# A decoder's opening stage: mask multiplied into the context tiles, null key as a row of the projection's weights

## The edit

The mask now comes as bytes, one row of 6656, broadcast over the 97 partitions of the context tiles. VectorE multiplies each loaded context chunk (97 rows, the last a row of ones) by it into a second buffer, `ctx_real`, from which the second layer's keys and values are projected. ScalarE first turns the last partition's row of the mask into its complement, in four pieces, and the null key stands as a 97th row of the key weights, so a masked column yields the null key from the product itself. The null key is normalised with all others; the separate addition, the multiplier `kmul` and the preparation of the null key go. Root, limit and product are one instruction on VectorE. Loaded context tiles have three buffers.

```diff
-        wkv1 = sb("wkv1", [CTX, 1024])
+        wkv1 = sb("wkv1", [CTX + 1, 1024])
+        real = sb("real", [CTX + 1, KVP], U8)
-        ctx_in = [sb(f"ctx_in{s}", [CTX + 1, 256]) for s in range(2)]
+        ctx_in = [sb(f"ctx_in{s}", [CTX + 1, 256]) for s in range(3)]
+        ctx_real = [sb(f"ctx_real{s}", [CTX + 1, 256]) for s in range(2)]
...
+        INVERT_AT = {at: slice(1664 * b, 1664 * b + 1664) for b, at in enumerate((0, 6, 19, 32))}
...
+                sp.dma_start(real[:], d.real_keys.partition_broadcast(CTX + 1)).then_inc(got_real, 16)
-                for s in range(2):
+                for s in range(3):
                     sp.dma_start(ctx_in[s][0:CTX, :], d.ctxT[:, 256 * s:256 * s + 256]).then_inc(got_ctx[s], 16)
                 for dst, src in ((ident[:], d.ident), (k.mhalf[:], d.mhalf), (bk0[:], d.bk0),
-                                 (mask_u8[:], d.mask_keys), (null[:], d.null_k.partition_broadcast(P)),
                                  (null_v[:], d.null_v)):
...
-                    if n + 2 < KV_CHUNKS:
-                        sp.dma_start(ctx_in[s][0:CTX, :], d.ctxT[:, 256 * (n + 2):256 * (n + 2) + 256])\
-                            .then_inc(got_ctx[s], 16)
+                    if n + 3 < KV_CHUNKS:
+                        sp.dma_start(ctx_in[n % 3][0:CTX, :], d.ctxT[:, 256 * (n + 3):256 * (n + 3) + 256])\
+                            .then_inc(got_ctx[n % 3], 16)
...
GpSimd
-                    e.wait_ge(null_sum, 1)
-                    finish(G.tensor_tensor(nroot[:], nsum[:], mhalf[:, 0:8], ALU.pow), null_root)
...
-                            need(e, scaled, tick)
+                            need(e, kn_done, tick)
                             finish(G.tensor_tensor(kroot[:], ksum[:], mhalf[:, 0:8], ALU.pow), rooted)
...
ScalarE
+                def invert(tick):
+
+                    row = real[CTX:CTX + 1, INVERT_AT[tick]]
+                    ACTIVATE(row, row, ACT.Copy, scale=-1.0, bias=1.0).then_inc(inverted, 1)
+
                 def context():
+                    e.wait_ge(got_real, 16)
+                    invert(0)
                     e.wait_ge(load_c, 16 * LOADS_C)
-                    e.wait_ge(masked, 1)
                     e.wait_ge(consts, CONSTS + 2)
                     for tick in range(TICKS):
+                        if tick and tick in INVERT_AT:
+                            invert(tick)
...
-                            ACTIVATE(v1_out[s][:, j, :], psV[:], ACT.Copy, scale=mask[:, t:t + 1]).then_inc(v1_done, 1)
+                            ACTIVATE(v1_out[s][:, j, :], psV[:], ACT.Copy).then_inc(v1_done, 1)
...
TensorE
-                            rows = ctx_in[t // 2 % 2][0:CTX, P * (t % 2):P * (t % 2) + P]
-                            e.wait_ge(got_ctx[t // 2 % 2], 16 * (t // 4 + 1))
+                            rows = ctx_real[t // 2 % 2][:, P * (t % 2):P * (t % 2) + P]
+                            e.wait_ge(masked, t // 2 + 1)
                             need(e, kn_done, t - 1)
...
-                            e.wait_ge(nulled, t + 1)
+                            e.wait_ge(kn_done, t + 1)
                             need(e, lo_done, t)
                             for h in range(4):
-                                ins = T.transpose(psT[:, h, :], kn2[:, t % 2, P * h:P * h + P], ident[:])
+                                ins = T.transpose(psT[:, h, :], kn[:, t % 2, P * h:P * h + P], ident[:])
...
VectorE
-                    e.wait_ge(load_c, 16 * LOADS_C)
-                    V.tensor_copy(mask[:], mask_u8[:]).then_inc(masked, 1)
-                    nullb = null[:].rearrange("p h f -> p (h f)")
-                    V.tensor_tensor(kn[:], nullb, nullb, ALU.mult).then_inc(null_done, 1)
-                    e.wait_ge(masked, 1)
-                    V.tensor_scalar(unmask[:], mask[:], -1.0, 1.0, ALU.mult, ALU.add).then_inc(masked, 1)
-                    e.wait_ge(null_done, 1)
-                    V.tensor_reduce(nsum[:], kn[:].rearrange("p (h f) -> p h f", h=8), AX.X, ALU.add).then_inc(null_sum, 1)
+                    def mask_chunk(n):
+                        if n in (0, 6, 13, 19):
+                            e.wait_ge(inverted, (0, 6, 13, 19).index(n) + 1)
+                        e.wait_ge(got_ctx[n % 3], 16 * (n // 3 + 1))
+                        need(e, v1_mm, 2 * n - 2)
+                        V.tensor_tensor(ctx_real[n % 2][:], ctx_in[n % 3][:], real[:, 256 * n:256 * n + 256], ALU.mult)\
+                            .then_inc(masked, 1)
+
+                    e.wait_ge(consts, CONSTS)
+                    mask_chunk(0)
                     for tick in range(TICKS):
-                        t = tick - 2
-                        if t == 0:
...
-                        if 0 <= t < KVT:
-                            e.wait_ge(kn_done, t + 1)
-                            need(e, k1_tr, t - 1)
-                            V.scalar_tensor_tensor(kn2[:, t % 2, :], nullb, unmask[:, t:t + 1], kn[:], ALU.mult, ALU.add)\
-                                .then_inc(nulled, 1)
                         yield
...
                             e.wait_ge(rooted, t + 1)
-                            need(e, kn_done, t)
-                            V.tensor_scalar(kmul[:], kroot[:], 1e12, mask[:, t:t + 1], ALU.min, ALU.mult).then_inc(scaled, 1)
-                            e.wait_ge(scaled, t + 1)
-                            need(e, nulled, t)
-                            V.tensor_tensor(kn[:].rearrange("p (h f) -> p h f", h=8),
-                                            psK[:, t % 2, :].rearrange("p (h f) -> p h f", h=8),
-                                            kmul[:].unsqueeze(2).to_broadcast([P, 8, 64]), ALU.mult).then_inc(kn_done, 1)
+                            need(e, k1_tr, t - 1)
+                            V.scalar_tensor_tensor(kn[:, t % 2, :].rearrange("p (h f) -> p h f", h=8),
+                                                   kroot[:].unsqueeze(2).to_broadcast([P, 8, 64]), 1e12,
+                                                   psK[:, t % 2, :].rearrange("p (h f) -> p h f", h=8),
+                                                   ALU.min, ALU.mult).then_inc(kn_done, 1)
                         yield
...
+                            if t % 2 == 0 and t // 2 + 1 < KV_CHUNKS:
+                                mask_chunk(t // 2 + 1)
                         yield
```

More of the change, by code:

```diff
@@ L127, in opening_stage @@
         wk0, wv0 = sb("wk0", [CTX, P]), sb("wv0", [CTX + 1, P])
-        wkv1 = sb("wkv1", [CTX, 1024])
+        wkv1 = sb("wkv1", [CTX + 1, 1024])
         bk0 = sb("bk0", [P, 1])
[L130 to L133, removed]
+        real = sb("real", [CTX + 1, KVP], U8)
         null_v = sb("null_v", [1, 8, 64])
         zeros = sb("zeros", [P, 256])
-        ctx_in = [sb(f"ctx_in{s}", [CTX + 1, 256]) for s in range(2)]
+        ctx_in = [sb(f"ctx_in{s}", [CTX + 1, 256]) for s in range(3)]
+        ctx_real = [sb(f"ctx_real{s}", [CTX + 1, 256]) for s in range(2)]
         ksq = sb("ksq", [P, 512])
-        ksum, kroot, kmul = sb("ksum", [P, 8]), sb("kroot", [P, 8]), sb("kmul", [P, 8])
-        kn, kn2 = sb("kn", [P, 512]), sb("kn2", [P, 2, 512])
+        ksum, kroot = sb("ksum", [P, 8]), sb("kroot", [P, 8])
+        kn = sb("kn", [P, 2, 512])
         kf, kr = sb("kf", [P, P]), sb("kr", [P, P])
@@ L180, in opening_stage @@
         load_c, consts, patched = sem("load_c"), sem("consts"), sem("patched")
-        got_ctx = [sem(f"got_ctx{s}") for s in range(2)]
+        got_ctx = [sem(f"got_ctx{s}") for s in range(3)]
         k1_mm, v1_mm, first_mm, k1_tr = [sem(n) for n in ("k1_mm", "v1_mm", "first_mm", "k1_tr")]
@@ L184, in opening_stage @@
             sem(n) for n in ("squared", "v1_done", "v0_done", "k0_done", "hi_done")]
-        masked, null_sum, null_root, null_done = [sem(n) for n in ("masked", "null_sum", "null_root", "null_done")]
-        summed, rooted, scaled, kn_done, nulled, lo_done, k0_split, split = [
-            sem(n) for n in ("summed", "rooted", "scaled", "kn_done", "nulled", "lo_done", "k0_split", "split")]
+        got_real, inverted, masked = sem("got_real"), sem("inverted"), sem("masked")
+        summed, rooted, kn_done, lo_done, k0_split, split = [
+            sem(n) for n in ("summed", "rooted", "kn_done", "lo_done", "k0_split", "split")]
         st_k0, st_v0, st_v1, st_k1 = [[sem(f"{n}{s}") for s in range(2)] for n in ("st_k0_", "st_v0_", "st_v1_", "st_k1_")]
@@ L203, in opening_stage @@
         s_wsq, s_wtot, s_wnew, s_wT, s_fast = sem("wsq"), sem("wtot"), sem("wnew"), sem("wT"), sem("fast")
-        LOADS_C, LOADS = 9, 7
-        CONSTS = 7
+        LOADS_C, LOADS = 7, 7
+        CONSTS = 8
+        INVERT_AT = {at: slice(1664 * b, 1664 * b + 1664) for b, at in enumerate((0, 6, 19, 32))}
         KV_CHUNKS = KVT // 2
@@ L462, in context @@
                             e.wait_ge(v1_done, t + 1)
-                            rows = ctx_in[t // 2 % 2][:, P * (t % 2):P * (t % 2) + P]
```

(26 more changed lines are left out.)

## The computation

```python
kv = einsum('bmd,de->bme', context, Wkv)          # 96 -> 1024
k, v = split(kv, 2, axis=-1)                      # 8 heads of 64 each
nk, nv = null_kv[0], null_kv[1]                   # one further key and value, the same for all heads
k, v = concatenate([nk, k]), concatenate([nv, v])
k = l2norm(k) * k_scale                           # l2norm: t / max(|t|, 1e-12), by head
sim = where(mask, q @ k, -max)                    # the null key is never masked
out = softmax(sim) @ v
```

## The kernel as it stood

| | us |
|---|---|
| median of 3 runs | 2906.21 (2903.73 to 2909.77) |
| profiled execution | 2900.46, span 2898.4 |
| TensorE busy in the span | 2435.3 (84%) |
| VectorE busy | 2152.0 (74%) |
| ScalarE busy | 1537.2 (53%) |
| GpSimd busy | 326.5 (11%) |
| last instruction of the opening stage's VectorE work starts | 355.34 |
| first VectorE instruction of the next stage starts | 369.80 |

### Its profile

The page is one execution under the profiler, slowest core; times in us unless marked ns, Lnnn a source line. Parts: engine busy times, 40 slices in busy tenths (PEclk is TensorE's granted clock), DMA queues, the critical chain, the costliest instruction groups (busy, mean ns, idle before and its releaser), DMA issues. The chain is left out here.

```text
span 2898.4 us, 35688 instructions
## 1 busy us (share of the span) xinstructions
PE 2435.3 (84%) x10348; PEld 897.3 (31%) x10348; DVE 2152.0 (74%) x3175; ACT 1537.2 (53%) x1848; POOL 326.5 (11%) x334
## 2 busy tenths in 40 slices
PE   6888725799999978999457479999999999995897
PEld 3555401122222213444112213333333333332343
DVE  6777658899999014444488689999999999966665
ACT  4544427576767963333243357666676666652111
POOL 5656620000000000000045000000000000000000
PEclk7989855899999988999779669999999999997999
DMA  3433479000000115776100512113113110112000
GB/s 95 134 112 127 149 113 118 21 24 24 26 24 24 31 30 156 191 192 186 25 0 0 124 45 68 29 42 88 30 30 94 35 30 28 32 35 102 0 0 7
DMA packets 186315, 189.78 MB, mean 65 GB/s; under 512 B 18286, under 2 KB 158259, under 8 KB 184909
## 3 DMA queue, kind: packets, MB, share of 16 engines
q1 hardware_dynamic: 186185, 188.10, 25.0%
HBM read 143.14 MB, written 41.42 MB: 64 GB/s over the span
## 5 line engine op out<-in xcount | busy, mean ns | idle before, releaser
L2415 DVE TENSOR_TENSOR y_acc<-y_acc,y_probs 128x1024 f32<-128x1024 f32 x408 | 496.3, 1216 | 34.0 <-ACT y_probs L2111 23.7
L2111 ACT ACTIVATE y_probs<-y_E,y_mask_bias 128x1024 f32<-128x1024 f32 x416 | 441.0, 1111 | 66.7 <-PE y_E L2196 58.7
L1080 ACT ACTIVATE x_probs<-x_E 128x1024 f32<-128x1024 f32 x408 | 396.8, 1021 | 137.5 <-PE x_E L1137 135.0
L1245 DVE TENSOR_REDUCE x_maxima<-x_M 128x1 f32<-128x496 f32 x676 | 420.2, 668 | 26.1 <-PE x_M L1119 14.5
L2205 PE MATMUL y_O<-y_probs,y_values 128*64 128x512 f32 x1664 | 403.1, 605 | 0.0
L2195 PE MATMUL y_E<-y_qa,y_ks 128*128 128x512 f16 x832 | 319.7, 384 | 1.2 <-ACT y_copied L2087 1.2
L2196 PE MATMUL y_E<-y_qb,y_ks 66*128 66x512 f16 x832 | 318.1, 382 | 0.0
L2087 ACT ACTIVATE y_copied<-y_M 128x1024 bf16<-128x1024 f32 x164 | 167.8, 1023 | 211.1 <-PE y_M L2162 211.1
L2353 DVE TENSOR_REDUCE y_maxima<-y_M 128x2 f32<-128x1024 f32 (+1 forms) x195 | 238.6, 1224 | 37.0 <-PE y_M L2162 26.3
L1566 DVE TENSOR_TENSOR f_hidden<-f_act_out,f_spread 128x512 f32<-128x512 f32 x160 | 110.7, 692 | 170.8 <-ACT f_act_out L1450 162.9
L1137 PE MATMUL x_E<-x_qs,x_keys 128*128 128x512 bf16 x816 | 220.8, 385 | 4.7 <-ACT x_probs L1080 2.9
(11 more groups left out here) (474 smaller groups left out, 3145.9 us busy)
## 6 DMA issues: line engine op xcount, KB each, us to landing
f_spread<-comb_dram SPq DMA_DIRECT2D x160, 256.0 KB, 3.9
y_values<-v_dram SPq DMA_DIRECT2D x208, 128.0 KB, 2.2
v_dram<-a_v_out SPq DMA_DIRECT2D x26, 512.0 KB, 2.8
k_dram<-a_k_parts SPq DMA_DIRECT2D x26, 512.0 KB, 3.6
x_values<-v_dram SPq DMA_DIRECT2D x100, 128.0 KB, 2.2
f_weights<-f_w_in SPq DMA_DIRECT2D x80, 128.0 KB, 2.2
y_ks<-k_dram SPq DMA_DIRECT2D x75, 128.0 KB, 2.9
v_dram<-a_v_out SPq DMA_DIRECT2D x26, 256.0 KB, 2.0
```

The source lines that it names most:

```text
L1080: nc.scalar.activation(probs[:, n % 2, 2 * g:2 * g + 2, :], psE[:, 2 * g:2 * g + 2, :], ACT.Exp).then_inc(exped, 1)
L1245: V.tensor_reduce(maxima[:, 2 * h + j, qt, c:c + 1], psM[(2 * entry + j) % 3][:, 0:CHUNK0], AX.X, ALU.max).then_inc(max_done, 1)
L2111: A(probs[:, i, :], psE[:, 2 * (i % 2):2 * (i % 2) + 2, :].rearrange("p a b -> p (a b)"), ACT.Exp, bias=mask_bias[:, bass.ds(c * TILES_IN_ ...
L2415: ins = V.tensor_tensor(acc[:, u % 2, :], acc[:, u % 2, :], probs[:, i, :], ALU.add)
```

## Timing with the edit

Run time went up by 0.75%.

The changed kernel takes 2927.84 us in the median of 4 runs (2926.59 to 2929.12); the kernel before took 2905.27 us in the same comparison (4 runs, 2903.73 to 2909.77). The ratio is 1.0075 (95% interval 1.0058 to 1.0093): the change made the kernel slower, by 22.6 us between the medians. The profiled execution took 2927.38 us, with a span of 2925.4 us.

A forecast was written before the change was run, and what follows sets the result against it. Only the opening stage, about 370 us, was to change, paced by whichever of TensorE and VectorE is late. Terms -8 - 10 + 4 = -14 us gave 2892 us, range 2874 to 2906.

The forecast's parts named there:

- the first tiles: First nine or so tiles of the opening stage, where VectorE leads: nearly all its saved work counted, 8 us won.
- the fast-weight updates: Updates in the opening stage, where TensorE waits for VectorE in few places: 10 of 34 us saved there counted.
- the end of the stage: Last tiles of the opening stage: GpSimd's powers and splits pace each tile at some 3.9 us, so nothing gained.
- the start: Before the first projection: 645 KB mask broadcast ahead of context tiles, an inversion and a product, about 4 us later.
- The forecast's own slow case: TensorE limits the updates, freed VectorE time idles, late mask delays 8 us or more: about 2912 us; slower given 0.12.
- VectorE's work: Opening stage: 57.0 us removed, less 3.4 and 10 us, net about 43 us less VectorE work, 0.8 us a tile.
- Two prices: VectorE: normalisation as one two-operation instruction priced like the old addition, 39.4 us; 26 mask products about 0.4 us each, 10 us.
- The two TensorE waits: TensorE waiting for VectorE in the updates: 11.0 us for the gradients and 10.3 us for the new weights.

## Review

### Why the prediction was wrong

It was forecast that the kernel would go from 2906 to 2892 us: 8 us won in the first tiles, 10 us in the fast-weight updates, nothing at the end of the stage, and 4 us lost at the start. It took 2927.84 us beside 2905.27 us for the kernel before, ratio 1.0075.

**The failed step: the start.** The forecast priced the new mask load by its bytes, 645 KB in place of 262 KB, added the inversion and the product, and came to a start 4 us later; the 97th row of the weights got no term at all. Measured were 39.4 us: the first projection began at 50.02 us instead of 10.60. The main cause of the outcome is that the change turns one load of 96 rows into one of 97 (the key and value weights, 388 KB) and adds another of 97 rows (the mask, 630.5 KB), and that in this kernel such a load runs as on one of 16 DMA engines, at 24 to 27 GB/s with a DMA share of 0.06 to 0.07; the kernel before moved 210 GB/s in the same stretch, 5 to 10 us, with a share of 0.77. With both loads made as 96 rows and 1 row the first projection began at 14.53 us and the kernel took 2893.79 us, a ratio of 0.9966 (0.9954 to 0.9977) to the kernel before, which took 2901.54 us beside it; with 112 rows in each, and so 15% more bytes, it was 15.09 us and 2893.85 us. With the weights alone left at 97 rows the start was at 28.55 us and the time 2907.07 us. A single zero row added to the old kernel's weights made that kernel slower by 0.44% (0.31 to 0.56). These agree with the Trainium skill, page "DMA: Bandwidth & Descriptors", section "Why a DMA increments its semaphore by 16 and not by 1": a copy is dealt out to the largest number of engines up to 16 that divides the size of the slowest dimension of its source and its destination, so 96 or 128 partitions use 16 and 127 use one. By that rule 97, a prime, gives one engine and 112 gives 16; the traces agree, with a DMA share of 0.06 to 0.07 for 97 rows and of 1.04 for 112.

**What was right of the start.** Once the two loads pass at full width, the start is 14.53 - 10.60 = 3.9 us later than before: the mask, its inversion and its product cost together what was forecast. The row count alone is the rest, 50.02 - 14.53 = 35.5 us. The forecast's own slow case (nothing gained, a start 8 us or more later) was put at about 2912 us; its terms give 2906 + 8 = 2914 us or more, and its delay too was a fraction of the one measured. That the kernel with both loads split, at 2893.79 us, lies near the forecast of 2892 us does not bear it out: beside 2901.54 us that is 8 us won where 14 were forecast, from other parts than it named.

**VectorE's work.** About 43 us less was forecast, and VectorE's busy time fell by 2152.0 - 2109.4 = 42.6 us. Two prices missed in opposite directions: the normalisation in one instruction took 35.4 us where 39.4 were priced, and the 26 mask products 11.6 us where 10 were.

**How much of it counts.** The forecast won 18 us behind the start; measured were 11.6 us in the changed kernel, 10.8 us with the mask split alone, 369.80 - 10.60 - (364.26 - 14.53) = 9.5 us with both loads split, and 7.7 us with 112 rows. Each is from one profile. The parts were put in the wrong places. Markers of the fast-weight job (the first product with a sigmoid, the last product of the outputs) divide the stage: in the first tiles 71.1 us became 68.7 from the first projection on, 2.4 us won where 8 were forecast; in the updates up to the last output product 245.0 us became 239.3, 5.7 us where 10 were forecast; from there to the next stage 43.2 us became 39.7, 3.5 us where none was forecast. The first and the last part repeat well: 67.8 to 68.9 us and 39.7 us in all four kernels with the change, 70.4 to 71.1 us and 43.2 to 43.4 us in the old kernel and in the old kernel with one zero row added to its weights. The updates do not: they took 239.3 to 242.9 us with the change, but 245.0 and 250.3 us in those two, whose work there is the same, so their gain is known only to some 5 us. The windows of the changed kernel: the first tiles, the updates, and the last tiles (columns: stretch, length, busy us and count of TensorE, its weight loads, VectorE, ScalarE and GpSimd, then granted clock, DMA share and GB/s).

```profile
50.00:119.00 69.00, 51.19 (x161) 29.19 (x162) 44.68 (x92) 41.45 (x79) 36.43 (x42) 0.78 0.25 83
119.00:349.00 230.00, 194.79 (x916) 129.13 (x914) 152.26 (x296) 111.81 (x270) 134.10 (x188) 0.90 0.38 128
...
358.00:384.00 26.00, 18.27 (x80) 9.82 (x79) 14.81 (x24) 14.31 (x36) 20.57 (x30) 0.96 0.43 153
```

The kernel before, windows of the same stretches:

```profile
10.00:82.00 72.00, 52.62 (x164) 30.20 (x164) 52.04 (x110) 42.87 (x82) 40.06 (x44) 0.79 0.29 94
82.00:316.00 234.00, 197.51 (x913) 131.10 (x911) 179.66 (x349) 111.10 (x265) 143.46 (x188) 0.89 0.38 125
...
327.00:356.00 29.00, 21.16 (x78) 11.13 (x77) 21.29 (x35) 14.79 (x35) 22.97 (x30) 0.86 0.43 146
```

In the updates VectorE lost 27.4 us of work (179.66 to 152.26), but TensorE is busy 195 of 230 us there, and most of the freed time became waiting. The two TensorE waits from which the forecast took its 10 us did not shorten; they were 11.0 and 10.3 us before. The waits of the changed kernel, 50 to 395 us (waiting line, releaser, total us, times, longest):

```profile
DVE a_A L803 <- PE a_b L588: 22.7, 15, 2.0
...
PE a_b L616 <- DVE a_fast L834: 11.6, 3, 4.0
...
PE a_b L563 <- DVE a_dgb L776: 11.3, 3, 3.8
```

The first of these waits in the kernel before, 50 to 375 us:

```profile
DVE a_A L810 <- PE a_b L583: 14.5, 15, 1.7
```

TensorE waits there for a chain of VectorE's own fast-weight steps; in both traces no context instruction stands between the last four steps to the new weights, nor between the last five to the gradients. VectorE in turn now waits 22.7 us for TensorE ahead of the masked product of the rounds, where it waited 14.5 us before.

**The end of the stage.** The forecast took GpSimd's powers, 1.96 us each, as fixed and counted nothing here. GpSimd does pace the last tiles (20.57 busy of 26 us), but its powers got shorter: 1690 ns in the mean instead of 1961, with the same operands. The trace of the kernel before shows with what the long ones go:

```profile
344.55 0.86 DVE L652 SCALAR_TENSOR_TENSOR a_kn<-a_null,a_unmask,a_kn 128x512 f32<-128x512 f32 x1
...
344.94 1.98 POOL L292 TENSOR_TENSOR a_kroot<-a_ksum,a_mhalf 128x8 f32<-128x8 f32 x1
...
348.42 0.74 DVE L652 SCALAR_TENSOR_TENSOR a_kn<-a_null,a_unmask,a_kn 128x512 f32<-128x512 f32 x1
...
349.56 1.65 POOL L292 TENSOR_TENSOR a_kroot<-a_ksum,a_mhalf 128x8 f32<-128x8 f32 x1
```

42 of its 52 powers start while VectorE's null-key addition (L652) is running; 41 of these, with about 0.5 us of the addition still to run, take 1.97 to 2.04 us, and one, with 0.18 us to run, takes 1.69 us. Of the other ten, eight take 1.64 to 1.69 us, and two that start during other VectorE products of 128x512 elements take 1.97 and 2.18 us. Not every VectorE instruction goes with a long power: the one at 349.56 us starts while a subtraction on the transposed keys (128x512) has 0.6 us to run, and takes 1.65 us. In the changed kernel the addition is gone, and 48 of 52 powers take 1.64 to 1.71 us. From one power to the next the last tiles take 3.8 to 3.9 us instead of 4.1 to 4.6. From the first to the last of the last six powers that is 19.13 us (359.41 to 378.54) instead of 21.54 us (328.02 to 349.56), or 2.4 of the 3.5 us. The other 1.1 us lie behind the last power, where the addition also stood. The granted clock of TensorE in these windows rose too, from 0.86 to 0.96. No run takes out the addition alone, so the cause here is read from the traces and not shown by an experiment.

### What to carry to other kernels

Before a tile grows by a row for a bias, a null key or a mask, look at what the added row does to its loads: here large loads of 97 rows ran at a DMA share of 0.06 to 0.07, as on one engine of 16, where 96 rows and 1 row apart, or 112 rows, came to over 1. Load the 96 rows and the one row apart, or pad to 112; both gave the time back. In a trace the sign is a DMA share near one sixteenth with everything else idle. A small load of this kind, such as the 48.5 KB one that the kernel before already had, does not stand out.

When an engine loses work, take the gain only from waits that the removed instructions themselves fill: 43 us less work of VectorE moved the stage by 8 to 12 us; TensorE was busy 85% of the updates. And ask what the removed instructions ran beside: the powers of GpSimd, which pace the last tiles, became 0.3 us shorter each.

### What the runs showed that was not expected

A slow load also holds the queue that issued it: with the 97-row loads ahead, issuing three context loads took 21.55 us, and 1.25 us with them split; in the changed kernel each of the small loads next behind took about 2 us to issue as well (2.00 us for the identity) instead of 0.43. So the loads behind it come late as well: with one zero row added to the old kernel's weights, the null value's load was issued at 16.41 us instead of 7.25, and by the trace it was for this load that the first projection waited.

GpSimd's power on 128x8 elements took 1961 ns in the mean in the kernel before and 1970 ns in the old kernel with a 97-row load, but 1690 and 1689 ns in the changed kernel and with both loads split. So it goes with what the change took from VectorE and not with the start; a single power took about 1.64 us in all of them where it was shortest. The long powers of the kernel before are those that start during VectorE's null-key addition, an instruction on 128x512 elements that the change removes.
